# Splitting the softmax row sum between GpSimd and VectorE in a windowed-attention layer stack

### What is the reference?

```python
sim = jnp.einsum('bhwie,bhwje->bhwij', bq, bk2) * QK_SCALE   # j runs over 2 * WINDOW = 64 keys
sim = jnp.where(mask, -jnp.finfo(sim.dtype).max, sim)
attn = jax.nn.softmax(sim, -1)
out = jnp.einsum('bhwij,bhwje->bhwie', attn, bv2)
...
for i in range(DEPTH):
    x = attn_layer(shift_tokens(x), Wqkv[i], q_scale[i], k_scale[i], Wo[i]) + x
    x = ffn_layer(shift_tokens(x), ln_g[i], ln_b[i], W1[i], b1[i], W2[i], b2[i]) + x
```

### What was edited?

GpSimd gets a further instruction, at the head of `normalise_probs`: it adds elements 32 to 63 of each row of exponentials to elements 0 to 31 and writes the 32 results to a new tile, `half_sums`. VectorE's reduction reads that tile, 32 numbers per row, and waits for GpSimd's semaphore in place of ScalarE's. The GpSimd instruction also waits until the reduction before it has read the tile. The rest of the order is as it was.

```diff
+        half_sums = sb("half_sums", [P, CTL * GH, WIN])
...
                     def sum_rows(w):
                         used = TL[w // GROUPS] * GH
-                        dve.wait_ge(expd, w + 1)
-                        v.reduce_sum(row_sum[:, 0:used], probs[:, 0:used, :], AX_X).then_inc(rows_summed, 1)
+                        dve.wait_ge(halved, w + 1)
+                        v.reduce_sum(row_sum[:, 0:used], half_sums[:, 0:used, :], AX_X).then_inc(rows_summed, 1)
                         dve.wait_ge(rows_summed, w + 1)
                         v.reciprocal(inv_sum[:, 0:used], row_sum[:, 0:used]).then_inc(sums_inverted, 1)
...
                     def normalise_probs(w):
                         used = TL[w // GROUPS] * GH
+                        pool.wait_ge(expd, w + 1)
+                        need(pool, rows_summed, w)
+                        tt(half_sums[:, 0:used, :], probs[:, 0:used, 0:WIN], probs[:, 0:used, WIN:2 * WIN], ALU.add).then_inc(halved, 1)
                         pool.wait_ge(sums_inverted, w + 1)
```

More of the change, by code:

```diff
@@ L255, in macaron @@
         scored, maxed, shifted, scaled, expd = sem("scored"), sem("maxed"), sem("shifted"), sem("scaled"), sem("expd")
-        rows_summed, sums_inverted, normed = sem("rows_summed"), sem("sums_inverted"), sem("normed")
+        halved, rows_summed, sums_inverted, normed = sem("halved"), sem("rows_summed"), sem("sums_inverted"), sem("normed")
         transposed, placed, placed_too = sem("transposed"), sem("placed"), sem("placed_too")
```

### Where does the old version spend its time?

One profiled execution on the slowest core, in us unless ns is written; L12 is line 12 of the kernel. 1 busy time (PEld: TensorE's weight loads), 2 busy tenths in 40 slices (PEclk: granted clock), 3 DMA queues, 4 the chain that ended last, 5 costly groups with the idle time before them and its releaser, 6 DMA issues.

```text
span 1253.8 us, 29618 instructions; the slowest of 8 cores (1225.4 to 1253.8 us)
## 1 busy us (share of the span) xinstructions
PE 1018.0 (81%) x11042; PEld 752.5 (60%) x11042; DVE 975.5 (78%) x2122; ACT 842.4 (67%) x1912; POOL 497.4 (40%) x463
## 2 busy tenths in 40 slices
PE   2788888888878888888667788888888798898895
PEld 1566666666656666666443556666666576676674
DVE  2888998898898989898724687876988867877773
ACT  2577686786876876877732477677678757757654
POOL 5444444445444435444300343443444433344330
PEclk9898998999998999999878789878999969879676
DMA  7210210220220020021100220210211201100000
GB/s 218 66 28 2 61 44 2 57 47 2 53 45 7 11 75 20 2 60 45 67 1 1 55 48 2 60 44 1 60 45 28 72 6 49 44 13 6 10 6 7
DMA packets 65469, 46.04 MB, mean 37 GB/s; under 512 B 52016, under 2 KB 53808, under 8 KB 65072
## 3 DMA queue, kind: packets, MB, share of 16 engines
q1 hardware_dynamic: 65328, 44.15, 13.7%
HBM read 37.67 MB, written 0.18 MB: 30 GB/s over the span
## 4 chain that ended last, share of the span: by engine, by line
PE 32%; DVE 31%; ACT 20%; issue 14%; DMA 1%; DVEq 1%; SPq 0%; POOL 0%; POOLq 0%; ACTq 0%
DVE q_terms L1045 5%; PE psum L492 5%; PE psum L391 5%; DVE newton L950 4%; DVE k_terms L1045 3%; ACT khat L797 3%; PE psum L453 3%; DVE newton L947 3%; PE psum L456 3%; ACT band L775 3%; PE psum L607 3%; ACT band L783 3%; PE psum L577 3%; PE psum L454 2%; DVE k_normed L1058 2%
## 5 line engine op out<-in xcount | busy, mean ns | idle before, releaser
L1311 POOL TENSOR_TENSOR probs<-probs,inv_sum 128x512 f32<-128x512 f32 (+1 forms) x96 | 89.8, 935 | 266.2 <-DVE inv_sum L1015 266.2
L509 PE MATMUL psum<-khat,q_rotated 128*32 128x256 f32 x2608 | 176.7, 404 | 0.0
L797 ACT ACTIVATE khat<-k_normed 32x512 f32<-32x512 f32 (+2 forms) x192 | 107.9, 562 | 97.1 <-DVE k_normed L1058 94.8
L1318 POOL TENSOR_TENSOR k_rotated<-k_terms 128x512 f32<-128x512 f32 (+2 forms) x96 | 107.1, 1116 | 163.0 <-DVE k_terms L1045 162.4
L1324 POOL TENSOR_TENSOR q_rotated<-q_terms 128x512 f32<-128x512 f32 (+2 forms) x96 | 107.5, 1120 | 145.9 <-DVE q_terms L1045 145.9
L391 PE MATMUL psum<-inv_rows,row_sel 128*128 128x64 f32 (+1 forms) x768 | 105.9, 282 | 69.7 <-DVE inv_rows L953 69.3
L391 PEld LDWEIGHTS psum<-inv_rows,row_sel 128*128 128x128 f32 x768 | 95.8, 194 | 105.1 <-DVE inv_rows L953 103.1
L492 PE MATMUL psum<-band,V 128*64 128x128 f32 (+2 forms) x1344 | 127.7, 331 | 25.7 <-ACT band L783 19.9
L1305 POOL TENSOR_TENSOR probs<-probs,inv_q 128x512 f32<-128x512 f32 (+1 forms) x96 | 94.5, 984 | 135.4 <-DVE probs L1036 135.4
L453 PE MATMUL psum<-xs,wqk_split 128*128 128x256 f32 (+2 forms) x384 | 128.6, 335 | 15.0 <-ACT xs L741 12.5
L1045 DVE SCALAR_TENSOR_TENSOR k_terms<-psum,vecs,rotary 128x512 f32<-128x512 f32 (+2 forms) x192 | 118.3, 658 | 26.3 <-ACT squares L803 26.3
(11 more groups left out here) (128 smaller groups left out, 2211.5 us busy)
## 6 DMA issues: line engine op xcount, KB each, us to landing
wqk<-w_qk_dram SPq DMA_DIRECT2D x48, 256.0 KB, 6.0
wv<-w_v_dram SPq DMA_DIRECT2D x12, 512.0 KB, 6.2
wo<-w_o_dram SPq DMA_DIRECT2D x12, 512.0 KB, 3.9
khat<-khat SPq DMA_DIRECT2D x48, 128.0 KB, 2.5
rotary<-rot_dram SPq DMA_DIRECT2D x2, 2048.0 KB, 12.0
w<-w_dram SPq DMA_DIRECT2D x12, 341.0 KB, 4.5
w<-w_dram SPq DMA_DIRECT2D x12, 192.0 KB, 3.2
V<-mask_dram SPq DMA_DIRECT2D x1, 768.0 KB, 6.1
```

Source lines behind the costliest of these rows:

```text
L509: last = mm(bank[WIN * q:WIN * (q + 1), j * width:(j + 1) * width], qr[:, ab, WIN * w:WIN * (w + 1)], khat[:, gv, ab, :, WIN * w:WIN * (w ...
L797: last = run(khat[rows, gw, :, h, WIN:WIN + TOK[m]], k_normed[rows, :, 0:TOK[m]], ACT.Copy)
L1318: tt(k_rotated[:, :, 0:t], k_terms[:, 0::2, 0:t], k_terms[:, 1::2, 0:t], ALU.add).then_inc(k_rot, 1)
```

### What were the times without the change?

| what | value |
| --- | --- |
| time, median of 3 runs | 1268.0 us (1255.54 to 1273.07) |
| the profiled execution: its own time, span | 1255.58 us, 1253.8 us |
| spans of the 8 cores | 1225.4 to 1253.8 us |
| TensorE busy | 1018.0 us (81%) |
| VectorE (DVE) busy | 975.5 us (78%) |
| ScalarE (ACT) busy | 842.4 us (67%) |
| GpSimd (POOL) busy | 497.4 us (40%) |
| chain that ended last | PE 32%, DVE 31%, ACT 20%, issue 14%, POOL 0% |

### Did it help?

The kernel now needs 3.2% more time.

The changed kernel took 1307.85 us, a median of 4 runs (1303.46 to 1310.79). The kernel before, timed on the same occasions, took 1268.72 us. The ratio is 1.0322, with a 95% interval of 1.0252 to 1.0392: slower by 3.2%, about 40 us, and outside the forecast range of 1270 to 1300 us. The chip has a second, slower state, and each ratio here compares only runs outside it, so a ratio is not always the quotient of the two medians beside it.

What follows compares the result with a forecast made beforehand. VectorE was taken to set the pace where the change acts; about 44 exposed delays at 0.5 us give 22 us, less some caught by other waits, so 19 us more: 1287 us, between 1270 and 1300.

Steps and rivals of the forecast that it cites:

- The handoff and its size: Between exponentials and row sum: GpSimd's 722 ns addition and two handoffs of about 0.05 us; sum starts 0.8 us later, ends 0.55 later.
- The gain of the shorter reduction, 0.26 us a sum: VectorE's row sum: halving the summed elements takes the reduction from 681 to 418 ns, saving 0.26 us per full sum.
- VectorE saves about 20 us of busy time: VectorE over the whole kernel: half of the summed elements go away, so its busy time falls by about 20 us.
- About 44 such places at 0.5 us give 22 us; some is caught by other waits, so 19 us: Groups 1 and 2, where key products follow the sum directly: about 44 of 48 places are delayed, net 19 us.
- In groups 0 and 3 the delay vanishes: Next VectorE work there waits 0.76 us for ScalarE's squares or 0.82 us for TensorE, hiding the 0.55 us delay.
- GpSimd's extra 60 us cost nothing by themselves: GpSimd is busy 40% and idles before its normalising multiplication, so 60 us more work there costs no time.
- The rival named in the forecast: Groups 1 and 2: ScalarE's squares, not the sum, release the chain, hiding the delay; about 1262 us, no separate chance given.

### Why was the prediction wrong: the direction was right, the clock was missing?

The forecast was 1287 us, 19 us above the kernel before, and the kernel took 1307.85 us, 40 us slower.

**The main cause of the loss.** Each step of the program works on four groups of heads, 0 to 3. VectorE's row sum now waits for an addition on GpSimd, in groups where everything behind it hangs on VectorE, and TensorE, which stands idle longer (267.1 us in place of 235.8), is granted a lower clock (0.860 on the slowest core, 0.897 before). With the split only in groups 1 and 2 of each step the kernel took 1295.94 us (ratio 1.0221); with it only in groups 0 and 3 it took 1276.49 us (1.0073). With eight products without use put into TensorE's idle time in group 2 of each step, in both kernels, the change cost 24.5 us in place of 40 (1277.67 against 1253.21 us).

**The handoff and its size: right.** It was said that the sum would start 0.8 us later and end 0.55 us later. In a group 1 the sum starts 0.84 us after the exponentials end, and the stretches that hold the sums of groups 1 and 2 grew by 0.6 us each in a step at full clock. The addition took 725 ns (722 forecast), the reduction 420 ns (418 forecast).

**The gain of the shorter reduction, 0.26 us a sum: right by the trace, uncertain in the time.** The reduction went from 681 to 420 ns. With 32 numbers per row summed (of a tile of ones) and no wait for GpSimd the kernel took 1258.05 us, ratio 0.9896, or 13 us less than before; 48 sums at 0.26 us are 12.5 us. The interval of that gain reaches from 3 to 23 us. "VectorE saves about 20 us of busy time" held for the sums (22 us) and not for VectorE (14 us), as other instructions of its own grew.

**"About 44 such places at 0.5 us give 22 us; some is caught by other waits, so 19 us": near the cost without the clock, and in part by luck.** At nearly equal clock the cost was 24.5 us, but that holds a cost of GpSimd's work which the forecast put at nothing; the waits alone were not measured apart.

**The step that failed: the sum counted delays and left out TensorE's clock.** It treated the products as taking the same time before and after; TensorE was busy 24 us longer with them (1041.9 us, 1018.0 before). About 15 of the 40 us are this missing term. Before, the granted clock fell to 0.76 in one quiet stretch of 4 us of a group 2; after, it was 0.58 there and 0.63 in the projections behind it, where it had been 0.80. One of TensorE's waits in that stretch is for VectorE's shifted residual, ahead of the layer norm's mean. In the views of TensorE's waits over the whole kernel (total us, times, longest), before and after:

```profile
PE psum L583 <- DVE z_shift L1138: 5.7, 8, 1.1
```

```profile
PE psum L584 <- DVE z_shift L1139: 11.7, 18, 1.1
```

That is 6 of the 31 us that TensorE's idle time grew. The projections run at the lower clock once this idle time has passed. The timeline of TensorE shows their seventh and eighth product in the kernel before, already quick again, and their counterparts after:

```profile
504.53 0.28 PE L453 MATMUL psum<-xs,wqk_split 128*128 128x256 f32 x1
504.64 0.28 PE L454 MATMUL psum<-xs,wqk_split 128*128 128x256 f32 x1
```

```profile
518.97 0.41 PE L454 MATMUL psum<-xs,wqk_split 128*128 128x256 f32 x1
519.18 0.41 PE L455 MATMUL psum<-xs,wqk_split 128*128 128x256 f32 x1
```

And the stretches of these products, with the granted clock as the third number from the end: in the kernel before the first six, then the last six; after, all twelve:

```profile
503.10:504.53 1.43, 1.43 (x11) 1.43 (x7) 0.97 (x4) 1.09 (x3) 0.00 (x0) 0.52 0.00 0
504.53:505.24 0.71, 0.71 (x9) 0.71 (x8) 0.69 (x2) 0.51 (x1) 0.00 (x0) 1.00 0.00 0
```

```profile
517.52:520.25 2.73, 2.73 (x17) 2.73 (x14) 1.24 (x5) 1.69 (x4) 0.77 (x1) 0.50 0.00 0
```

Their starts lie 0.12 us apart at the full level of the clock (six products in the 0.71 us from 504.53) and 0.21 us apart at the half level. All twelve projections of this stretch ran at the slow spacing after the change, where the kernel before came back after the sixth. In two steps of the second stack the clock fell from 1.00 to 0.81 and 0.80, and they took 5.75 and 8.15 us longer, where the plain wait accounts for about 1.1 us (two delays of 0.55 us). Over ten steps of each stack on all cores, the mean step of the first stack grew by 1.4 us at almost the same clock, and that of the second by 3.2 us, with the clock falling from 0.91 to 0.83. That the clock is a cause and not a companion is shown by the eight products without use in group 2: they add work, and took 30 us from the changed kernel and 16 us from the kernel before. Why the second stack loses its clock more easily was not taken apart. That TensorE's rate is cut to half after a lack of recent activity is what the Trainium skill states ("TensorE: Matmul & The Clock Gate", "Part 1: The HAM clock gate"); the trace agrees, with spacings of 0.21 and 0.12 us for products of one shape at a granted clock of 0.50 and 1.00.

The sign was there before the change. The cores run one program, and in the profiled execution before, core 0 needed 1225.4 us at a mean clock of 0.930 and core 7 needed 1253.8 us at 0.897:

```profile
core 0: 1225.4 us, clock 0.930
...
core 7: 1253.8 us, clock 0.897
```

The other engines were busy alike on the two (VectorE 977.0 and 975.5 us, ScalarE 840.9 and 842.4, GpSimd 498.0 and 497.4), and TensorE was not (983.5 and 1018.0). A kernel whose cores lie 28 us apart, with TensorE's clock and busy time as the only difference seen, is one where a delay of half a microsecond ahead of idle TensorE can cost much more than its length.

**"In groups 0 and 3 the delay vanishes", and "GpSimd's extra 60 us cost nothing by themselves": both wrong, by up to 10 us, which may be the same 10 us.** The waits behind the sum did catch it: the stretch from group 3 to 0 stayed at 13.80 us. But with the split in these two groups alone the kernel took 1276.49 us (ratio 1.0073), and with the addition made in all groups and read by nobody it took 1273.53 us (ratio 1.0077, 5 to 10 us). The addition on GpSimd overlaps instructions of VectorE that read two tensors from SBUF, and these stretch: in the kernel whose sums nobody reads, the root of the layer norm went from 225 to 319 ns and the low half of the input, at 223 columns, from 388 to 610 ns; in the changed kernel they took 328 and 612 ns. The Trainium skill states this contention ("GPSIMD Engine Reference", "8. Key points": GpSimd "Shares its SBUF interfaces with VectorE"); the runs agree, with those numbers. In the kernel whose sums nobody reads, those stretched instructions add under 5 us of VectorE's busy time. How the rest of the 10 us came about was not taken apart; the granted clock was slightly lower (0.897 and 0.889 for the two dies, 0.903 and 0.910 before), which fits the same clock effect but is not shown by a run.

**The rival named in the forecast, that the exposed sums are hidden behind ScalarE's squares,** fell: the time was to be 1262 us, and the stretches with the sums of groups 1 and 2 grew by 0.6 us each.

### What carries over to other kernels?

Handing half of a short operation to a slower engine puts that engine's whole instruction and a handoff on the path in exchange for half of the short one: here 0.8 us came in for 0.26 us saved (a 725 ns addition with its handoff, for a reduction that went from 681 to 420 ns). Look first at what stands between the producer's end and the consumer's start; if that is 0.04 us, anything put there is paid in full wherever no other wait stands behind it.

Where the granted TensorE clock of one program differs from core to core, or falls in one stretch of every step, count a new delay ahead of idle TensorE at more than its length: here a change that cost 24.5 us at nearly equal clock cost 40. And count a GpSimd instruction by which VectorE instructions it will run beside, not only by GpSimd's free time.

### What did the runs show of the hardware?

In one program, two cores with equally busy VectorE, ScalarE and GpSimd took 1225.4 and 1253.8 us, at a granted clock of 0.930 and 0.897.

Eight products of 128x256 without use per step, in TensorE's idle time, made a tuned kernel faster by 1.0% (interval 0.7 to 1.4%) and raised the granted clock from about 0.905 to 0.94.

Projections of one shape (128x256) started every 0.12 us at a granted clock of 1.00 and every 0.21 us at 0.50.

A VectorE instruction with two SBUF inputs took up to 1.6 times as long with a GpSimd addition beside it (388 to 610 ns).
